# A recurrent cell whose three part sums of a column move from three blocks of PSUM to side by side

## The diff under test

A state multiply's output of three parts and eight sequences had the parts 128 words apart and the sequences side by side. Now the three parts of a sequence are side by side, and the sequences three words apart. The reduction, whose pattern is the same one turned, reads 24 numbers in a row. So that the input's products and the bias fall on the first part of each sequence, their 128 columns are written with a step of three words. The same words of the bank are used; the fills that keep TensorE busy are unchanged, and no instruction is added or taken away.

```diff
         def part_sets(slot, j):
             parity, s = divmod(slot, BLK)
-            return bank[parity][j][:, 0:PARTS * SET].rearrange("p (a t c) -> p a t c", a=PARTS, t=BLK)[:, :, s, :]
+            return bank[parity][j][:, s * PARTS * B:(s + 1) * PARTS * B].rearrange("p (c a) -> p a c", a=PARTS)
+
+        def input_set(parity, j):
+
+            return bank[parity][j][:, 0:PARTS * SET:PARTS]
...
             def multiply_input(parity, j, k, w):
                 for a in range(PARTS):
-                    mm = pe.matmul(bank[parity][j][:, 0:SET], w_block("z", w, j, k),
+                    mm = pe.matmul(input_set(parity, j), w_block("z", w, j, k),
                                    upper(xpart[:, parity, a, :, cols(k)]),
                                    start=(k == w == a == 0), stop=False, skip_group_check=True)
                 return mm
...
             def add_bias(parity, j):
                 for a in range(PARTS):
-                    pe.matmul(bank[parity][j][:, 0:SET], ident[:], upper(bias_s[:, a, j:j + 1]).broadcast_to([P, SET]),
+                    pe.matmul(input_set(parity, j), ident[:], upper(bias_s[:, a, j:j + 1]).broadcast_to([P, SET]),
                               start=False, stop=False, skip_group_check=True)
```

## The computation

```python
def step(h, z_t):
    gate = jax.nn.sigmoid(h @ Wh.T + z_t @ Wz.T + b)
    h_new = jnp.tanh(h * leak + gate * z_t)      # leak = 1 - alpha
    return (h_new, h_new)
_, hs = jax.lax.scan(step, h_t, jnp.swapaxes(z, 0, 1))   # z = x
x = x + jnp.swapaxes(hs, 0, 1)
```

## The kernel as it stood

| what | before |
|---|---|
| time, median of 3 (lowest to highest) | 2211.29 us (2210.78 to 2211.45) |
| the profiled execution | 2212.26 us, span 2210.4 us |
| TensorE, multiplies (PE) | 94% busy, 63415 |
| TensorE, weight loads (PEld) | 90% busy, 63415 |
| VectorE (DVE) | 89% busy, 17710 |
| ScalarE (ACT) | 55% busy, 8449 |
| chain of waits, by engine | PE 54%, DVE 35%, ACT 6%, issue 4% |
| granted TensorE clock | 0.999 |

### Profiler output for the unedited kernel

How to read it: one execution, slowest core, us unless ns; L and a number is a source line. 1 busy time by engine, 2 the same in 40 slices (tenths; PEclk the granted TensorE clock), 3 DMA queues, 4 the chain that set the end, 5 groups by cost and what they waited for, 6 DMA issues and landing times.

```text
span 2210.4 us, 156044 instructions
## 1 busy us (share of the span) xinstructions
PE 2080.2 (94%) x63415; PEld 1981.4 (90%) x63415; DVE 1969.1 (89%) x17710; ACT 1205.2 (55%) x8449; POOL 331.3 (15%) x784
## 2 busy tenths in 40 slices
PE   9999999999999999999999999999999999999998
PEld 8898888988888888888988889888889888898888
DVE  8888888888888888888888888888888888888888
ACT  4555555555555555555555555555555555555555
POOL 3111111111111111111111111111111111111110
PEclk9999999999999999999999999999999999999999
DMA  2000000000000000000000000000000000000000
GB/s 63 17 23 14 24 23 14 23 14 23 24 14 24 20 18 24 14 24 23 14 24 14 23 24 14 23 19 19 24 14 24 23 14 23 14 23 23 14 19 14
DMA packets 20882, 45.65 MB, mean 21 GB/s; under 512 B 2752, under 2 KB 2880, under 8 KB 20160
## 3 DMA queue, kind: packets, MB, share of 16 engines
q1 hardware_dynamic: 19728, 35.66, 5.0%
q10 hardware_dynamic: 432, 0.02, 0.0%
HBM read 18.89 MB, written 16.78 MB: 16 GB/s over the span
## 4 chain that ended last, share of the span: by engine, by line
PE 54%; DVE 35%; ACT 6%; issue 4%; POOL 0%; DMA 0%; ACTq 0%; POOLq 0%
PE bank L309 45%; DVE bank L527 14%; DVE bank L517 11%; ACT bank L421 6%; PE bank L296 6%; DVE arg_s L527 5%; DVE hist L483 3%; DVE hist L489 3%; PE bank L304 2%; PE bank L321 1%; POOL leak L218 0%; DMA bias_s<-bias_dram 0%; POOL hist L229 0%; POOL xpart L237 0%; POOL zu L233 0%
## 5 line engine op out<-in xcount | busy, mean ns | idle before, releaser
L309 PE MATMUL bank<-hist,wh_whole 128*128 128x24 bf16 x16384 | 1352.0, 174 | 124.8 <-DVE hist L489 124.7
L309 PEld LDWEIGHTS bank<-hist,wh_whole 128*128 128x128 bf16 x16384 | 1249.6, 97 | 223.2 <-DVE hist L489 199.3
L309 PE MATMUL bank<-hist,wh_rest 128*128 128x24 bf16 x16384 | 1337.1, 173 | 0.0
L309 PE MATMUL bank<-hist,wh_third 128*128 128x24 bf16 x16384 | 1336.8, 173 | 0.0
L309 PEld LDWEIGHTS bank<-hist,wh_rest 128*128 128x128 bf16 x16384 | 1260.9, 97 | 0.0
L309 PEld LDWEIGHTS bank<-hist,wh_third 128*128 128x128 bf16 x16384 | 1227.4, 96 | 0.0
L421 ACT ACTIVATE bank<-bank 128x8 f32<-128x8 f32 x4096 | 652.0, 162 | 956.2 <-DVE bank L517 941.7
L517 DVE TENSOR_REDUCE bank<-bank 128x8 f32<-128x24 f32 x4096 | 726.9, 192 | 234.2 <-PE bank L309 234.2
L489 DVE TENSOR_TENSOR hist<-hist 128x8 f32<-128x8 f32 x4092 | 615.2, 161 | 0.0
L483 DVE TENSOR_TENSOR hist<-hist 128x8 f32<-128x8 f32 x4092 | 584.3, 163 | 0.0
L527 DVE TENSOR_TENSOR_SCAN bank<-bank,zu 128x16 f32<-128x16 f32 x3072 | 495.1, 191 | 0.1
(11 more groups left out here) (32 smaller groups left out, 823.9 us busy)
## 6 DMA issues: line engine op xcount, KB each, us to landing
xpart<-x_dram SPq DMA_DIRECT2D x64, 256.0 KB, 3.0
y_dram<-ybuf SPq DMA_DIRECT2D x63, 256.0 KB, 2.0
wz_whole<-wz_dram SPq DMA_DIRECT2D x4, 256.0 KB, 4.6
wh_whole<-wh_dram SPq DMA_DIRECT2D x4, 256.0 KB, 6.6
y_dram<-ybuf SPq DMA_DIRECT2D x1, 240.0 KB, 2.0
alpha_s<-alpha_dram ACTq DMA_DIRECT2D x1, 2.0 KB, 3.3
hist<-h_dram ACTq DMA_DIRECT2D x1, 16.0 KB, 3.8
bias_s<-bias_dram ACTq DMA_DIRECT2D x1, 2.0 KB, 4.3
```

The lines of the kernel that those rows point to most:

```text
L309: return pe.matmul(part_sets(slot, j), w_block("h", w, j, k), upper(hist[:, (slot - 1) % BODY, :, cols(k)]), start=False, stop=False, skip ...
```

## A guess before measuring

VectorE's chain set the 2.14 us step; with doubled 128-column writes TensorE would, at 2.42 us on average. 0.28 us x 1008 steps = 282 us, plus 9 us at the start, gave a stated 2490 us, range 2190 to 2520.

## Timing with the edit

Run time went up by 10.9%.

The kernel takes 2452.75 us (median of 3 runs, 2452.74 to 2453.39) against 2211.29 us before: a ratio of 1.1093, with a 95% interval of 1.1078 to 1.1108. It is 241 us slower.

The account below looks back on a forecast made before the run.

Parts of the forecast that it names:

- the direction: Whole kernel: slower, with chance 0.60, against 0.20 for the same and 0.20 for faster.
- Main cause: Input and bias multiplies of 128 columns: writing three words apart takes twice as long, about 55 ns more each.
- TensorE takes over the pace: Each step: TensorE, needing 1.84 to 2.01 of 2.14 us before, would need 2.42 on average and replace VectorE's chain.
- The sum: Whole kernel: 282 us for the steps and 9 us for the start are added; 2490 us was predicted.
- the two step lengths: TensorE's time per step after the change: 2.34 us in a plain step, 2.67 in a bias step, mean 2.42.
- the four fills: TensorE's fills in each step: about 0.11 us of the 1.84 us it needs in a plain step before the change.
- 282: Steps' share of the loss: 0.28 us in each of 1008 steps, 282 us.
- The 9 us for the start: Before the first step: 156 input and bias writes with stepped columns cost 9 us more.
- The part sum's reading: VectorE's part sum: one run in place of jumps between 24 numbers gains little, as it takes 192 ns against 161 for eight.
- the strongest case for a faster kernel: Stepped write free, each step's first part sum 31 ns shorter on the chain: 2179 us; faster had chance 0.20.
- The short multiplies hide their stepped write: State multiplies, 24 columns in about 25 ns each, mostly the weights' time: the stepped write should add nothing.

## Afterwards

### Why the direction, the cause and the range were right, and where the sum was off

**Main cause: right, and shown.** The forecast was that a wide multiply, 128 columns of the input's or the bias's product, would take twice as long when each column lands three words from the last. Back to back before the first step it went from 56.4 to 109.2 ns. With the wide writes alone put back side by side the kernel took 2222.04 us, so 231 of the 241 us of the loss are theirs. The doubling had been an assumption, which no row of the profile before could settle; that it held is in part luck. The Trainium skill, page "SBUF — State Buffer", section "Door 1: The DMA port swizzle", says that PSUM lines hold eight bytes and that any non-contiguous pattern slows matmuls. The runs agree with the eight bytes: with the wide columns written as pairs that begin at even words, each pair six words after the last, the kernel took 2221.89 us, and with the same pairs one word later 2452.96. They do not agree with "any": the even pairs are not contiguous, and their wide multiplies stayed at 217 ns, as with 128 words in a row.

**TensorE takes over the pace: right.** It had 0.3 us of room in a plain step and about 0.15 in one with a bias, since the chain through VectorE set the pace, with 2.14 us for both kinds of step. Twelve dearer multiplies in a bias step and nine in a plain one use that up. The step became 2.29 and 2.62 us, with 99% of the chain on TensorE.

**The sum: a little high.** 2490 us was forecast and 2452.75 measured, inside the range of 2190 to 2520. That range held everything from a free to a doubled wide write, so that it held says little. The terms that were mis-sized are the two step lengths. The forecast had 2.34 and 2.67 us, both 0.05 too long: a wide multiply gained 53 ns and not 55, so that nine gained 0.47 us and not 0.50, and TensorE's step before the change was put at 1.84 us, where 2.29 - 0.47 = 1.82 fits (the four fills take 0.09 us, not 0.11). The terms as written also add up to 2211 + 282 + 9 = 2502, not to the 2490 given. The 9 us for the start were nearly right: the first state multiply came 8 us later.

**The part sum's reading: almost right.** Little was expected from reading 24 words in a row; the measured gain is zero, 192 ns both ways. With that reading as the only thing left of the change the kernel took 2210.65 us against 2210.69. So the strongest case for a faster kernel, a first part sum up to 31 ns shorter in each step, had nothing in it: not even without the dear writes would the change have paid.

**The short multiplies hide their stepped write: half wrong.** They do as far as TensorE's pace goes: 48 take 1.22 us before and after, 25 ns each. The Trainium skill, page "VectorE: DVE Perf Modes", section "The TRN2 errata — SBUF-src ops pay a fixed extra latency per instruction", gives a matmul the larger of 60 cycles and six more than its columns; the trace agrees with the 60, as 25.4 ns at 2.4 GHz are 61 cycles for 24 columns. What fills these 25 ns, the loading of weights as the forecast had it or something else, no run here separates. But the end of a multiply is later: 183 ns are shown instead of 173, and where VectorE sets the pace a part sum waits for that end. With stepped state multiplies and wide writes side by side the kernel was 10.2 us slower than before, 10 ns in each of 1024 steps, and the first part sum of a step began 864 ns after the step's first state multiply instead of 853. Ten ns is 24 columns at the 0.41 ns a column measured on the wide ones. With the state multiplies' columns in one run too the kernel was even with before. In the changed kernel itself TensorE's pace covers this in all but the last 16 steps.

### What to carry to other kernels

Before a layout in PSUM is changed for the reader's sake, look at how TensorE's successive columns fall: the wide outputs here wanted every two of them in one aligned pair of words. A step of two or three words took a wide multiply from 56 to 109 ns, while gaps after whole aligned pairs were free. A stepped output of 24 columns hid behind the 25 ns from one multiply to the next but still ended about 10 ns later, which counts where an engine waits for that very multiply. And a stepped read is not slow because it looks untidy (192 ns here with jumps and without): try the tidy read by itself first.

### What was not expected of the hardware

The forecast did not think of the alignment of a pair, and it decides the matter: the same 64 pairs of columns, moved by one word, turned 2221.89 into 2452.96 us, the time of a step of two (2452.92) and of three (2452.75) within 0.3 us. And VectorE's reduction of 24 numbers costs 192 ns whether they lie in a row or in three runs of eight 128 words apart.
